# Four-block network on one core: quantizer periods written out, images and moments of the next stage made in the one before

## The diff under test

Four things are done. The quantizer's opening squares the codes on VectorE instead of ScalarE and asks for `ct_slot` on ScalarE's DMA queue; the priming blocks go, and all 64 periods are written out with constant waits. In the drain, VectorE takes the moments of block 0 and writes stage two's `xpad` image of it. Stage two copies group 0's shifted images straight from `xpad` into `xi` and `xr` on three engines, with no transfer; the other groups still go by DMA. In the last two groups of stage two, VectorE takes the moments of blocks 0 to 2 and normalises them into `xpad` for the scan, and VectorE does the last group's three operations that GpSimd did; the scan's block then handles block 3 alone.

```diff
-        def periods(eng, period, drain):
-            for i in range(UNITS):
-                period(i, i, True, 0, None)
-            with eng.Fori(0, (NC - 2) // 2) as q:
-                for u in range(2):
-                    for i in range(UNITS):
-                        period(q * (2 * UNITS) + (UNITS * (1 + u) + i), i, True, 1 - u, q + 1)
-            for i in range(UNITS):
-                period(ALL - UNITS + i, i, True, 1, NC // 2)
+        def periods(period, drain):
+            for w in range(ALL):
+                stage, i = divmod(w, UNITS)
+                period(w, i, True, stage % 2, (stage + 1) // 2 if stage else None)
             for i in range(drain):
                 period(ALL + i, i, False, 0, None)
-        prime(nc, semaphores)
...
# opening, sync engine
-            for g in range(G):
-                sp.dma_start(ct_slot[C * g:C * g + C, 0, :], io["codes_t"][0]).then_inc(s_ct0, 16)
# opening, scalar engine, behind the first constants
+            for g in range(G):
+                act.dma_start(ct_slot[C * g:C * g + C, 0, :], io["codes_t"][0]).then_inc(s_ct0, 16)
...
-            nc.scalar.activation(squares[:], squares[:], ACT.Square).then_inc(s_square, 1)
# opening, vector engine (the difference of ct_slot stood first before)
+            dve.wait_ge(s_codes, START + 16 * G)
+            nc.vector.tensor_tensor(squares[:], squares[:], squares[:], ALU.mult).then_inc(s_square, 1)
+            dve.wait_ge(s_square, START + 1)
+            nc.vector.tensor_tensor(squares[:, :, PAIRED:], squares[:, :, PAIRED:], squares[:, :, :PAIRED],
+                                    ALU.subtract).then_inc(s_square, 1)
+            dve.wait_ge(s_ct0, START + 16 * G)
+            nc.vector.tensor_tensor(ct_slot[:, 0, PAIRED:], ct_slot[:, 0, PAIRED:], ct_slot[:, 0, :PAIRED],
+                                    ALU.subtract).then_inc(s_diff0, 1)
...
# quantizer's drain, vector engine: next_moments in drain period 1, next_image in drain period 2
+            def next_moments():
+                dve.wait_ge(s_out, START + 2)
+                for h in range(2):
+                    nc.vector.bn_stats(nstats[:, 0, h, :], X[:, h * HALF:(h + 1) * HALF]).then_inc(s_next, 1)
+                dve.wait_ge(s_next, START + 2)
+                nc.vector.bn_aggr(nmv[:, 0, :], nstats[:, 0]).then_inc(s_next, 1)
+            def next_image():
+                dve.wait_ge(s_next_std, START + 1)
+                nc.vector.reciprocal(nrstd[:, 0:1], nstd[:, 0:1]).then_inc(s_next, 1)
+                dve.wait_ge(s_next, START + 4)
+                nc.vector.tensor_scalar(xpad[:, 0, 1:H + 1, 1:W + 1],
+                                        X[:, 0:HW].rearrange("p (y x) -> p y x", x=W),
+                                        nmv[:, 0, 0:1], nrstd[:, 0:1], ALU.subtract, ALU.mult).then_inc(s_next_x, 1)
...
# stage two, group 0 of block 0
+        DIRECT = {"act": (0, 1, 2), "dve": (3, 4, 5, 6, 8), "pool": (7,)}
+        def direct(copy, e):
+            for n in DIRECT[e]:
+                kx, ky = divmod(n, 3)
+                src = xpad[0:C, 0, ky:ky + H, kx:kx + W].rearrange("p (a r) (b c) -> p a b r c", r=PATCH, c=PATCH)
+                if n < 8:
+                    dst = xi[C * (n % 4):C * (n % 4) + C, n // 4, 0, :]
+                    copy(dst.rearrange("p (a b r c) -> p a b r c", a=PAIRS, b=PAIRS, r=PATCH),
+                         src).then_inc(s_direct[e], 1)
+                else:
...
+                        copy(dst, src[:, :, 2 * u:2 * u + 2]).then_inc(s_direct[e], 1)
...
# stage two, scalar engine
+            direct(nc.scalar.copy, "act")
+            for n in range(FIRST_ACT_TAPS):
+                lay_tap(nc.scalar.copy, n, 0).then_inc(s_xta, 1)
+            act.wait_ge(s_gn, START + 3 * (J - 1))
+            nc.scalar.activation(std[:, 1:], mv[:, 1:, 1], ACT.Sqrt, bias=eps[:]).then_inc(s_std, 1)
+            act.wait_ge(s_xn, START + J - 1)
...
# stage two, vector engine
+            direct(nc.vector.tensor_copy, "dve")
+            nc.vector.tensor_tensor(wc[:], wd[:], wh[:], ALU.mult).then_inc(s_wc, 1)
+            for n in range(FIRST_ACT_TAPS, 9):
+                lay_tap(nc.vector.tensor_copy, n, 0).then_inc(s_xtd, 1)
# (then moments and normalising of blocks 1 to 3, as before)
...
# stage two: behind group 2 of block 3
+            def next_moments():
+                for j in range(J - 1):
+                    for h in range(2):
+                        at = j * HW + h * HALF
+                        nc.vector.bn_stats(nstats[:, j, h, :], X[:, at:at + HALF]).then_inc(s_next, 1)
...
+                    nc.vector.bn_aggr(nmv[:, j, :], nstats[:, j]).then_inc(s_next, 1)
# stage two: ahead of the products of group 3 of block 3
+            def next_images():
+                dve.wait_ge(s_next_std, START + 1)
+                nc.vector.reciprocal(nrstd[:, 0:J - 1], nstd[:, 0:J - 1]).then_inc(s_next, 1)
...
+                    nc.vector.tensor_scalar(flat[:, j, 0:HW], X[:, j * HW:(j + 1) * HW], nmv[:, j, 0:1],
+                                            nrstd[:, j:j + 1], ALU.subtract, ALU.mult).then_inc(s_next_xn, 1)
...
+                    if last:
+                        nc.vector.tensor_tensor(sq[:], cen[:], cen[:], ALU.mult).then_inc(s_tail, 1)
# (and y[1] and y[3] of the last group in the same way, on the vector engine instead of GpSimd)
...
# scan's block, TensorE: the first half has no wait
             for half in range(2):
-                pe.wait_ge(s_xn, START + 2 * half + 2)
+                if half:
+                    pe.wait_ge(s_xn, START + 1)
```

More of the change, by code:

```diff
@@ L52, with block_l0 @@
 LOWEST = -3.0e38
[L55 to L64, removed]
+def block_l0(nc, ps, X, io, const, w1, next1):
+    START = 0
+    xpad, nstats, nmv, nstd, nrstd = (next1[name] for name in ("xpad", "stats", "mv", "std", "rstd"))
     ident16, iota, eps = const["ident16"], const["iota"], const["eps"]
@@ L333, in period @@
                                   start=True, stop=True).then_inc(s_side, 1)
-            periods(pe, period, DRAIN)
+            periods(period, DRAIN)
         @block.scalar
@@ L375, in period @@
                 early, fresh, mid, late = (back(w, i, par, n) for n in (1, 2, 3, 4))
+                if isinstance(w, int) and w == ALL + 2:
+                    act.wait_ge(s_next, START + 3)
+                    nc.scalar.activation(nstd[:, 0:1], nmv[:, 0:1, 1], ACT.Sqrt, bias=eps[:]).then_inc(s_next_std, 1)
                 for k in range(SLOTS):
@@ L411, in period @@
                             distance(v, vi, k // 2)
-            periods(act, period, DRAIN)
+            periods(period, DRAIN)
         @block.gpsimd
@@ L437, in _ @@
                     left, other = other, left
+            for edge in (0, H + 1):
+                nc.gpsimd.memset(xpad[:, :, edge, :], 0.0).then_inc(s_border, 1)
+            for edge in (0, W + 1):
+                nc.gpsimd.memset(xpad[:, :, 1:H + 1, edge:edge + 1], 0.0).then_inc(s_border, 1)
+            pool.wait_ge(s_border, START + 4)
             pool.wait_ge(s_in, START + 16 * (len(CONSTS) - len(FIRST_CONSTS)))
@@ L489, in period @@
                     near(early[0], early[1], 1)
-            periods(pool, period, 0)
+            periods(period, 0)
         @block.vector
         def _(dve):
[L495 to L500, removed]
             def measure(n, j):
@@ L553, in _ @@
                                            in1=csq_left[:], op0=ALU.mult, op1=ALU.add).then_inc(s_csq, 1)
+            invert(0, first)
             dve.wait_ge(s_csq, START + 4)
             nc.vector.tensor_copy(csq[:], csq_left[:]).then_inc(s_csq, 1)
+            normalise(0)
             def find(i, k):
@@ L639, in drain @@
                                             ALU.mult).then_inc(s_product, 1)
+                if i == 1:
+                    next_moments()
+                if i == 2:
+                    next_image()
                 if done:
                     leave(done[1])
-            periods(dve, drain, DRAIN)
+            periods(drain, DRAIN)
             dve.wait_ge(s_out, START + UNITS)
+            dve.wait_ge(s_next_x, START + 1)
 PATCH = 8
@@ L662, with block_l1 @@
 L1_WEIGHTS = ("l1_wh", "l1_wd", "l1_fa", "l1_fb", "l1_fc", "l1_lnw", "l1_lnb", "l1_wp", "l1_bp")
-def block_l1(nc, ps, X, io, const, w1):
+def block_l1(nc, ps, X, io, const, w1, next1, next2):
+    START = 0
+    xpad, stats, mv, std, rstd = (next1[name] for name in ("xpad", "stats", "mv", "std", "rstd"))
+    nstats, nmv, nstd, nrstd = (next2[name] for name in ("stats", "mv", "std", "rstd"))
     ident, eps = const["ident"], const["eps"]
@@ L705, in block_l1 @@
         biased = t("biased", [P, 2, BANK])
-        s_border = sem("border")
         s_wc = sem("wc")
-        s_gn = [sem("gn_first"), sem("gn_rest")]
+        s_gn = sem("gn_rest")
+        s_direct = {e: sem("direct_" + e) for e in ("act", "dve", "pool")}
+        s_next = sem("next_stats")
+        s_next_std = sem("next_std")
```

(95 more changed lines are left out.)

81 lines of the change are left out of this document (46 added, 35 removed).

## The program it belongs to

```python
def _gn(v, G=32, eps=1e-05):
    g = v.reshape(B_, G, C_ // G, H_, W_)
    m = jnp.mean(g, axis=(2, 3, 4), keepdims=True)
    s = jnp.var(g, axis=(2, 3, 4), keepdims=True)
    return ((g - m) / jnp.sqrt(s + eps)).reshape(v.shape)

# block 0: residual quantizer, 8 stages of 512 codes of 32 numbers
def stage(res, cb):
    d = jnp.sum(res * res, axis=1, keepdims=True) - 2.0 * jnp.einsum('ne,ke->nk', res, cb) + jnp.sum(cb * cb, axis=1)
    q = cb[jnp.argmin(d, axis=1)]
    return (res - q, q)
_, qs = jax.lax.scan(stage, x, codebooks)

# block 1: 1x1 then depthwise 3x3 convolution, product of 8x8 patches in the frequency domain, layer norm, 1x1
hidden = jnp.einsum('bchw,oc->bohw', x, w_hidden) + b_hidden
hidden = depthwise_3x3(hidden, w_dw) + b_dw
q, k, v = jnp.split(hidden, 3, axis=1)
out = irfft2(rfft2(patches(q)) * rfft2(patches(k)))
out = (out - mu) / jnp.sqrt(var + 1e-05) * ln_w + ln_b
y = jnp.einsum('bchw,oc->bohw', v * out, w_proj) + b_proj

# block 2: four directional scans over rows and columns
def step(carry, row):
    new = row + jax.nn.relu(conv1d(carry, w, b))
    return (new, new)

x = x + quantizer(_gn(x)); x = x + block1(_gn(x)); x = x + scans(_gn(x)); x = x + block3(_gn(x))
```

## The kernel as it stood

| what | value |
|---|---|
| measured, median of 3 (lowest, highest) | 1588.69 us (1586.28, 1595.27) |
| profiled execution's own time | 1591.24 us |
| span of its trace | 1589.1 us |
| PE, DVE, ACT, POOL busy | 1362.0, 1238.6, 973.1, 1045.7 us |
| first score matmul starts | 29.94 us |
| last operation of the quantizer on DVE starts | 876.11 us (0.69 us long) |
| first operation of stage two on DVE, first convolution on PE | 879.17 us, 890.78 us |
| first copy of a convolution's result on ACT | 896.36 us |
| last group's products on DVE | 1076.63 us |
| first operation of the scan's block on DVE | 1094.00 us |
| first matmul of a scan step | 1107.41 us |

### One profiled run, no edit

One profiled execution on the slowest core, in us unless ns is written; L12 is line 12 of the kernel. 1 busy time (PEld: TensorE's weight loads), 2 busy tenths in 40 slices (PEclk: granted clock), 3 DMA queues, 4 the chain that ended last, 5 costly groups with the idle time before them and its releaser, 6 DMA issues. The chain is left out here.

```text
span 1589.1 us, 36189 instructions
## 1 busy us (share of the span) xinstructions
PE 1362.0 (86%) x11812; PEld 579.0 (36%) x11812; DVE 1238.6 (78%) x5000; ACT 973.1 (61%) x1650; POOL 1045.7 (66%) x773
## 2 busy tenths in 40 slices
PE   3899999999999999999997599994888857686775
PEld 1333333333333333333332466661665621121111
DVE  4999999989999899999998455545222247887886
ACT  2488888878888788888884244432000015756655
POOL 4589999979999889999993033323000028998986
PEclk9999999999999999999999799996999978998878
DMA  7000000000000000000000554421000011102001
GB/s 179 9 1 9 4 2 12 2 11 5 2 9 4 11 5 2 10 4 2 2 1 2 124 115 91 92 62 54 2 2 1 2 46 45 45 1 46 14 14 27
DMA packets 24618, 42.60 MB, mean 27 GB/s; under 512 B 8576, under 2 KB 14208, under 8 KB 24416
## 3 DMA queue, kind: packets, MB, share of 16 engines
q1 hardware_dynamic: 22112, 37.90, 9.9%
q10 hardware_dynamic: 2304, 2.24, 0.5%
HBM read 9.20 MB, written 2.10 MB: 7 GB/s over the span
## 5 line engine op out<-in xcount | busy, mean ns | idle before, releaser
L451 POOL TENSOR_SCALAR l_onehot<-l_ib,c_iota 128x512 bf16<-128x512 f16 x250 | 391.3, 1566 | 58.4 <-ACT l_ib L398 58.4
L560 DVE FIND_INDEX8 l_idx<-l_top,l_scored 128x8 uint32<-128x256 f32 x1024 | 413.7, 421 | 0.0
L256 PE MATMUL ps<-l_ct_slot,l_res 32*128 32x512 f32 x2048 | 409.3, 610 | 0.0
L577 DVE CUSTOM_DVE_ANT_0 l_scored<-ps,l_gain 128x256 f32<-128x256 f32 x1024 | 377.7, 417 | 18.5 <-ACT l_gain L380 17.7
L380 ACT ACTIVATE l_gain<-ps 128x768 f32<-128x768 f32 (+1 forms) x384 | 284.1, 740 | 116.5 <-PE ps L256 115.6
L1716 POOL TENSOR_TENSOR l_isum<-l_term 128x512 f32<-128x512 f32 x160 | 204.5, 1307 | 40.0 <-DVE l_term L1820 22.5
L279 PE MATMUL ps<-l_onehot,l_cbp_slot 128*32 128x512 bf16 x3072 | 215.9, 389 | 4.0 <-ACT l_signed L404 1.7
L250 PE MATMUL ps<-l_csq,l_row_slot 32*128 32x512 bf16 x1024 | 154.8, 396 | 19.6 <-DVE l_top L577 12.6
L256 PEld LDWEIGHTS ps<-l_ct_slot,l_res 32*128 32x128 f32 x2048 | 155.3, 194 | 11.4 <-issue 0.9
L1446 PE MATMUL ps<-l_isum,w_l_w_dsc 64*64 64x512 f32 x640 | 105.3, 718 | 62.5 <-POOL l_isum L1716 61.5
L398 ACT CAST l_ib<-ps 128x512 f16<-128x512 f32 x256 | 149.4, 583 | 2.0 <-PE ps L270 2.0
(11 more groups left out here) (178 smaller groups left out, 1940.4 us busy)
## 6 DMA issues: line engine op xcount, KB each, us to landing
l_xi<-l_xt SPq DMA_DIRECT2D x128, 128.0 KB
l_xi<-l_xz SPq DMA_DIRECT2D x36, 144.2 KB, 3.1
X<-in_x SPq DMA_DIRECT2D x16, 128.0 KB, 7.0
l_xr<-l_xt SPq DMA_DIRECT2D x32, 64.0 KB
out<-X SPq DMA_DIRECT2D x16, 128.0 KB, 2.1
l_ct<-in_codes_t SPq DMA_DIRECT2D x4, 448.0 KB, 10.6
l_ct_slot<-l_ct SPq DMA_DIRECT2D x7, 256.0 KB, 2.3
l_cbp_slot<-l_cbp SPq DMA_DIRECT2D x8, 96.0 KB, 1.9
```

Source lines behind the costliest of these rows:

```text
L256: pe.matmul(ps[:, at + n - FIRST[k], :], res[rows, i, P * tt:P * (tt + 1)], ct_slot[rows, par, :], start=False, stop=True, skip_group_chec ...
L451: nc.gpsimd.tensor_scalar(onehot[:, i % 2, g, 0, :], ib16[:, i % 2, g, :], iota[:, 0:1], None, ALU.is_equal).then_inc(s_near, 1)
L560: nc.vector.max_index(idx8[:, i % 2, n, :], top[:, i % 2, n:n + 1].to_broadcast([P, 8]), scored[:, WIDE * (k % 3) + n - FIRST[k], :]).then ...
L577: nc.vector.tensor_tensor_reduce(out=scored[:, WIDE * (k % 3) + m, :], in0=ps[:, WIDE * (k % 2) + m, :PAIRED], in1=gain[:, WIDE * (k % 2) ...
```

## Expected

In the quantizer's steady periods VectorE was taken as always busy and TensorE nearly so, so gains lay outside them. Terms 9 + 7.5 + 5 + 0.5 - 1 = 21 us saved gave 1567 us, range 1559 to 1576.

## Timing with the edit

Change in run time: -1.2%.

The changed kernel took 1569.89 us (median of four runs, 1565.64 to 1571.21), against 1587.49 us for the kernel before beside it. The ratio is 0.9876, with a 95% interval from 0.9836 to 0.9916: 17.6 us by the medians, and 13 to 26 us by the interval. The prediction was 1567 us, 1559 to 1576.

The account below looks back on a forecast made before the run.

Parts of the forecast that it names:

- Opening: Quantizer's opening: squaring on VectorE, an earlier operand request and no priming block start scores near 22 us, 7 to 8 us won.
- Loop: Quantizer's hardware loop: straight code loses VectorE's idle time at the two jumps back, about 9 us; nothing won inside a period.
- the forecast's worst case: Quantizer's straight code: fetching cannot keep up, stalls of 7 x 4.7 us, ending at 1610 us; slower by over 0.5%: 0.02.
- Drain: End of the quantizer: its drain gives back about 1 us.
- Stage two's opening: Start of stage two: no priming block or first transfer, but ScalarE copies behind VectorE's images; 4 to 5 us, perhaps another later.
- End of stage two and scan's opening: Last group's products about 7 us later, less 1.7; scan opens 6 to 6.5 us sooner; together 0 to 1 us won.

## Looking back

### Why the prediction was right, and which terms were off

The main cause of the 17.6 us is the quantizer, by its earlier start and its code without a hardware loop. Its opening moved the first score matmul from 29.9 to 18.1 us, 11.9 us. With the old order of the opening put back into the changed kernel, the time rose from 1569.9 to 1579.5 us. Writing the periods out was worth 6.8 us when done alone (ratio 0.9957, interval 0.9939 to 0.9974). What was done in and around stage two came to nothing: by the traces 1.6 us were won up to its last group but one, 2.2 lost at its end and 1.3 in the quantizer's drain.

**The total held because errors cancelled.** The prediction was 21 us, the measurement 17.6, so the number is right in part by luck. The opening was undersized by some 4 us; stage two with its end was oversized by some 6 and the loop by 1 to 2.

**Opening, predicted 7 to 8 us, 11.9 seen.** The mechanism was right: the squares' difference had stood behind an operand that is needed only later. The priming block, a small block at the start in which the engines meet and every semaphore is raised, was taken as 1.7 us, the size of the one between two blocks of the network. At the start of the program it cost 3.1 to 3.3: the first transfer was issued at 3.85 us and now at 0.74, and with the old order but no priming block scores start at 26.7 instead of 29.9. The reordering is worth 8.6. VectorE had the squares ready for TensorE at 9.2 us, and the last step of the norms was moved ahead of the normalising.

**Loop, predicted 9 us, 6.8 timed alone, 7.7 in the traces.** The prediction read VectorE's idle time at the two jumps back, 5.4 + 3.1 + 0.9 us, and took a written-out period to run at the rate of one in the loop. The first reading holds: with straight code VectorE is busy through both places, and no stall of the jumps' size appeared elsewhere, so the forecast's worst case, a stall at each of the seven turns from one quantizer stage to the next, did not come. The second does not: a period takes 12.42 us in the loop and 12.48 written out, in the kernel before as well, and 48 periods give back 2.8 us of the 10.4 that the jumps cost. The interval of the timed gain, 4.1 to 9.7 us, holds the forecast, so the times alone do not show this; the traces do.

**Drain, predicted 1 us given back, 1.3 seen, and right by luck.** Between the residual update ahead of VectorE's first idle time and the last operation lie 17.2 us instead of 15.9. The 1 us was meant as the price of VectorE's added moments and image. But just ahead of this stretch two matmuls of TensorE took 2.05 us at a granted clock of 0.51, where they had taken 1.10 at 1.00, and 24 more took 1.67 instead of 1.48: that is some 1.1 of the 1.3 us. In another execution with the same additions, in which the two matmuls took 1.10 us, the stretch was 16.0 us, so the additions themselves cost 0.2 us.

**Stage two's opening, predicted 4 to 5 us and perhaps another later, 0.5 seen at the first products and 1.6 up to the last group but one.** The step that failed is what the wait does to TensorE. The prediction had seen that ScalarE would copy the convolution's result only behind VectorE's three images, and the copy did come at 874.3 us, 17.1 us behind the quantizer's last operation instead of 20.3. It had not seen that TensorE, idle 5.8 us in the meantime, would do the second half of the convolution at the lower of its two clock levels, 1.2 GHz (a granted clock of 0.50): 5.49 us for 16 matmuls that took 2.87. The Trainium skill, in "TensorE: Matmul & The Clock Gate", section "What's actually happening", says that the throttled clock is the default and that activity releases it; this trace agrees, with 0.50 for these matmuls and 0.90 to 1.00 for those behind them. With ScalarE's copies put ahead of that wait in a run of their own, the same matmuls took 2.87 us behind an idle time of 0.25 us, and the first products came 8.2 us earlier. But only 3.3 us of that reached the end of stage two, as ScalarE then waited 3.9 us for the transfers of the other groups, and four matmuls of TensorE behind that wait took 1.98 us instead of 1.08.

**End of stage two and scan's opening, predicted 0 to 1 us won, 2.2 lost.** Three images of the scan were made ahead of the last group's products. The delay of the last products (7 us predicted, 6.8 seen) and the gain by three operations on VectorE (1.7 predicted, 1.6 seen when the moments are moved back) were right. The scan's opening gave 5.35 us instead of 6 to 6.5, with its one remaining image at 2.23 us beside GpSimd's memsets, where two images took 1.53 us before. And twice the clock was missed again: four matmuls behind an idle time of 8.3 us took 1.98 us instead of 1.08, and the first scan steps lost 1.55 us at a granted clock of 0.60. With moments and images of the three blocks moved back to the scan's block, the third scan step came 3.8 us earlier in the one trace that was taken. This part of the change is a loss.

### What to carry to other kernels

Look at a hardware loop's jumps before its body: here each jump back left VectorE idle for 3 to 5 us, which a window of 10 us shows and an average hides. Then compare the length of a period inside the loop with that of one written out: 0.06 us of 12.4 took back over a quarter of the gain. Work that is moved out of one block's opening must fall into another's idle time; ahead of the products that TensorE waits for, three images cost more than they saved (6.8 us against 5.4). And a wait in front of TensorE is priced also with the matmuls behind it at half the clock, as in three places here, so a gain that starts a first half earlier and then holds up the second half is worth much less than the earlier start. A difference of 1 or 2 us between two traces is not yet the change's: with the same code, the way from the first score to the first sign operation differed by 2.6 us.

### What the runs showed of the hardware that was not expected

- A jump back of a loop of 16 periods (some 200 us of work) left VectorE idle for 5.4 and 3.1 us, with 11 packets of instructions on one queue in the 30 us around the first, where straight code had one. The Trainium skill, in "Advanced Engine Details and Errata", section "Control Flow Timing", gives about 108 ns for a compare-and-branch; the idle times here are 30 to 50 times that, so the branch by itself does not account for them.
- A written-out period of the quantizer took 12.48 us and one in the loop 12.42, although VectorE executes fewer instructions per period in straight code (77 against 89, with no register operations among them). The cause stays open.
- One VectorE image of 1024 float32 values took 2.23 us beside GpSimd's two memsets (2.0 us together), where two such images had taken 1.53 us. With the scan's images back in its block, so that all but the first 0.2 us of them lay behind the memsets, two took 1.54 us. In the opening two normalisings of 512 values took 3.02 us, against 1.39 before; GpSimd was at work in both cases, in other operations, and the difference was not followed up. The Trainium skill, in "SBUF — State Buffer", section "Who interferes with whom", says that VectorE and GpSimd share one pair of ports under an exclusive lock. The trace shows the slow image but not the lock: the image ends 0.56 us behind the memsets, less than the 0.77 us that one takes alone.
- TensorE's slow start differs between executions, and it costs time. Six score matmuls took 1.92 us at the start of both traces, at 34.95 us before the change and at 23.05 after it, and 1.02 us later on. The windows' granted clock of 1.00 from 30 to 70 us in the trace of before does not fit these durations, while the 0.50 from 18 to 48 us after the change does. The matmuls turned fast 36 us behind the first score in both traces, but 55 us behind it with the old order of the opening. From the first score to the first sign operation it was 73.6 us before, 72.9 in the changed kernel and 75.8 with the old order. It was 70.4 us in the run with the scan's moments moved back, whose quantizer code is that of the changed kernel and whose matmuls stayed fast from 54.0 us on, where those of the changed kernel were slow once more from 61.9 to 68.2.
